# Moving the cross-partition reduction of the softmax sums behind the next load of V

### What is the reference?

```python
q = (inputs_q @ Wq).reshape(b, sq, H, HD) * (1.0 / np.sqrt(HD))     # 256 queries
k = (inputs_kv @ Wk).reshape(b, skv, H, HD)                         # 4096 keys
v = (inputs_kv @ Wv).reshape(b, skv, H, HD)
scores = jnp.einsum('bqhd,bkhd->bhqk', q, k)
attn = jax.nn.softmax(scores, axis=-1)
ctx = jnp.einsum('bhqk,bkhd->bqhd', attn, v).reshape(b, sq, H * HD)
return ctx @ Wo
...
x = x + _L0_xattn_ref(_layernorm(x), ctx_2048, Wq, Wk, Wv, Wo)      # then five further blocks
```

### What does the change do?

`add_sums(h - 1)` on GpSimd moves from chunk 0 of head h, where it came right behind `largest_score(h)`, to chunk 1 of head h, behind the `load_v` of that chunk.

```diff
                     if h and j == 0 and n != TAIL:
                         largest_score(h)
-                    if j == 0 and 0 < h < XH - 1:
+                    if j == 1 and 0 < h < XH - 1:
                         add_sums(h - 1)
```

### Where does the old version spend its time?

How to read it: one execution, slowest core, us unless ns; L and a number is a source line. 1 busy time by engine, 2 the same in 40 slices (tenths; PEclk the granted TensorE clock), 3 DMA queues, 4 the chain that set the end, 5 groups by cost and what they waited for, 6 DMA issues and landing times.

```text
span 1636.7 us, 23093 instructions
## 1 busy us (share of the span) xinstructions
PE 1596.5 (98%) x8798; PEld 1255.9 (77%) x8798; DVE 1171.8 (72%) x2127; ACT 728.1 (44%) x981; POOL 194.6 (12%) x247
## 2 busy tenths in 40 slices
PE   9999999999999999999999999999999999999998
PEld 7888888888888888878888887787857757545544
DVE  5556888888888888888888889999583762633333
ACT  4334554555445554454555546555341361322221
POOL 0001011010110101011010111111100072011110
PEclk9999999999999999999999999999999999999999
DMA  7876555565565555464554453334421517489994
GB/s 236 229 230 195 155 145 141 143 161 135 165 164 138 146 148 149 123 181 134 129 137 130 133 138 101 97 104 132 145 85 47 206 52 299 187 255 416 423 424 172
DMA packets 125660, 283.48 MB, mean 173 GB/s; under 512 B 7728, under 2 KB 83696, under 8 KB 119408
## 3 DMA queue, kind: packets, MB, share of 16 engines
q1 hardware_dynamic: 103248, 201.27, 37.6%
q0 software_dynamic: 22304, 80.75, 17.3%
HBM read 207.51 MB, written 74.48 MB: 172 GB/s over the span
## 4 chain that ended last, share of the span: by engine, by line
PE 51%; issue 34%; DVE 8%; POOL 3%; ACT 2%; DMA 2%; SPq 0%; POOLq 0%; DVEq 0%; ACTq 0%
PE bank L41 11%; PE bank L502 10%; PE bank L470 7%; PE bank L2328 5%; PE bank L526 2%; POOL v_back L1181 2%; PE bank L2367 2%; PE bank L1894 2%; PE bank L2353 2%; PE bank L525 1%; PE bank L1908 1%; DVE S L928 1%; DVE e_parts L960 1%; DMA v_back<-v_dram 1%; POOL esum_t L1203 1%
## 5 line engine op out<-in xcount | busy, mean ns | idle before, releaser
L502 PE MATMUL bank<-wv_parts,cT_hi 128*128 128x512 f32 x1024 | 333.6, 389 | 0.7 <-DMA wv_parts<-wv_dram 0.6
L502 PEld LDWEIGHTS bank<-wv_parts,cT_hi 128*128 128x128 f32 x1024 | 192.3, 188 | 40.8 <-DMA wv_parts<-wv_dram 1.0
L470 PE MATMUL bank<-cT_hi,wk_hi 128*128 128x512 f32 x512 | 201.4, 393 | 0.5 <-DVE cT_lo L856 0.3
L470 PE MATMUL bank<-cT_lo,wk_hi 128*128 128x512 f32 x512 | 200.1, 391 | 0.0
L470 PE MATMUL bank<-cT_hi,wk_lo 128*128 128x512 f32 x512 | 200.0, 391 | 0.0
L502 PE MATMUL bank<-wv_parts,cT_lo 128*128 128x512 f32 x512 | 199.3, 389 | 0.0
L702 ACT CAST e_parts<-S 128x1024 fp32r<-128x1024 f32 (+1 forms) x129 | 134.9, 1045 | 143.2 <-PE bank L526 137.3
L960 DVE TENSOR_TENSOR e_parts<-S,e_parts 128x1024 fp32r<-128x1024 f32 (+1 forms) x129 | 155.8, 1208 | 51.4 <-ACT e_parts L702 49.2
L693 ACT ACTIVATE S<-S 128x1024 f32<-128x1024 f32 (+1 forms) x129 | 136.0, 1054 | 121.5 <-DVE S L928 119.8
L879 DVE TENSOR_TENSOR mx<-mx,S 128x256 f32<-128x256 f32 x390 | 165.2, 424 | 26.7 <-ACT S L687 16.4
L949 DVE TENSOR_TENSOR esum<-esum,S 128x256 f32<-128x256 f32 x360 | 152.3, 423 | 9.5
(11 more groups left out here) (327 smaller groups left out, 2795.7 us busy)
## 6 DMA issues: line engine op xcount, KB each, us to landing
w<-in_w_moe SPq DMA_DIRECT2D x32, 2304.0 KB
v_dram<-v_out SPq DMA_DIRECT2D x112, 512.0 KB, 4.5
v_back<-v_dram POOLq DMA_DIRECT2D x110, 512.0 KB
ctx_nat<-in_ctx SPq DMA_DIRECT2D x8, 1024.0 KB, 5.2
ctx_raw<-in_ctxT SPq DMA_DIRECT2D x7, 1024.0 KB, 8.7
v_dram<-v_back SPq DMA_DIRECT2D x14, 512.0 KB, 4.8
v_late<-v_dram POOLq DMA_DIRECT2D x14, 512.0 KB
wv_parts<-wv_dram POOLq DMA_DIRECT2D x6, 1024.0 KB, 9.3
```

The costliest lines, as they stand in the source:

```text
L470: t = e.matmul(banks[b][:], l, r, start=(c == 0 and m == 0), stop=(c == DT - 1 and m == 2))
L502: t = e.matmul(banks[b][:], l, r, start=(c == 0 and m == 0), stop=(c == DT - 1 and m == 2))
```

### How fast was the old version?

| | |
|---|---|
| measured time, median of 3 (lowest, highest) | 1638.69 us (1638.4, 1640.04) |
| the profiled execution: time, span | 1638.69 us, 1636.7 us |
| TensorE busy | 1596.5 us, 98% |
| VectorE busy | 1171.8 us, 72% |
| ScalarE busy | 728.1 us, 44% |
| GpSimd busy | 194.6 us, 12% |
| 560 to 630 us (about one early head): TensorE, VectorE, GpSimd busy | 69.17, 59.85, 6.80 of 70 us |
| 1034 to 1086 us (one late head): TensorE, VectorE, GpSimd busy | 48.57, 47.87, 8.14 of 52 us |
| mean of one shift (L928), split of e (L960), split of k (L863), 256-wide addition into esum (L949) | 1226, 1208, 687, 423 ns |
| mean of one store of scores (L687) | 1011 ns |

### What was expected?

The prediction took TensorE, issuing almost without a gap, as tightest in the early heads and VectorE in heads 12 to 14. It added 18 + 0.6 + 13.5 = 32 us, giving 1671 us, between 1659 and 1684.

### Faster or slower?

The edit cost 3.6% of the run time.

The changed kernel takes 1698.96 us (median; 1697.85 to 1700.86), against 1639.37 us (1638.4 to 1640.31) for the kernel before on the same chip: ratio 1.0365, 95% interval 1.0347 to 1.0383. That is 60 us slower, where 32 were forecast, and above the upper end of the forecast range, 1684 us. The profiled execution spans 1696.5 us, before 1636.7 us.

A forecast was written before the change was run, and what follows sets the result against it.

The forecast's parts named there:

- the 0.3 us for each of heads 4 and 8: Heads 4 and 8: a second V unit (2.7 us) stands there, so they lose perhaps 0.3 us each.
- the 2.0 us for each of the other nine: Early heads with one V unit: scores of chunk 1 start 2.6 us late, and TensorE loses 2.0 us per head.
- What waits, and how long: Head 6: VectorE slips 4.5 us before overwriting esum; the copy of scores waits, so scores of chunk 1 start 2.6 us late.
- The same loss in all nine such heads, 18 us: Nine early heads: each loses TensorE 2.0 us, VectorE catching up afterwards in its gaps; 18 us together.
- Heads 12 to 14 lose 4.6 us each: Late heads, VectorE tighter: sum_e slips 5.3 us with a 2.70 us reduction; about 4.6 us reaches each end, 13.5 together.

### Why the prediction had the direction and missed the size

The main cause of the 60 us is that VectorE may not start the sums of a head before GpSimd has reduced those of the last one, and this reduction now stands behind a load of V that is issued only after the weighing of chunk 0. With the reduction left in its new place and only VectorE's wait taken away, by a copy of the sums, the kernel took 1646.35 us instead of 1699, 5.7 us over the kernel before. So the wait costs all but these 5.7 us, which are the copy and the overlap of the reduction with VectorE's work in its new place.

Two steps of the prediction failed, both in the early heads, 1 to 11: the 0.3 us for each of heads 4 and 8, which lost 8.2, and the 2.0 us for each of the other nine, which had no term for TensorE's clock and came to 3.1 on average. The late heads, 12 to 14, make no V units.

A *V unit* is the part of V for 128 keys and four heads: TensorE makes it, ScalarE and VectorE move it out of its bank into the buffer `v_out` (the eviction), and a transfer takes it from there to memory (the spill).

- **What waits, and how long: right.** The prediction said that VectorE would slip by 4.5 us at the first sum of an early head, and that the next head's scores of chunk 1 would start 2.6 us late because the store of scores waits for that sum. The trace has 4.5 and 2.8 us, with ScalarE's store as the releaser.
- **Loss of an early head with one V unit beside the wait, 2.0 us: near, where the clock held.** Heads 2, 6, 10 and 11 became 2.1, 2.1, 2.6 and 2.7 us longer.
- **The same loss in all nine such heads, 18 us: the term was too small, since it had no clock in it.** Measured are 27.9 us. In heads 1, 3, 5, 7 and 9 the granted clock fell from 1.00 (2.4 GHz) to 0.50 (1.2 GHz) behind the same 2.6 us wait, at once in head 1 and some 0.8 us after the wait in head 3; their matmuls of the scores then started every 0.21 us instead of 0.12, and the heads grew by 3.3 to 3.9 us. With the waits filled by matmuls that nobody needs, the clock stayed at 1.00, these five heads gave back 6.3 us, and all nine together lost 21.6. The Trainium skill, TensorE: Matmul & The Clock Gate, section "What's actually happening", says that a gate passes half or all of the pulses by how busy the array has been lately, and that it judges by a free-running window, so that where the work falls in it matters; the trace agrees, as the same wait was answered by the low clock in five of nine heads, and not at the same point behind it. What sets heads 1, 3, 5, 7 and 9 apart from the other four was not tested.
- **Heads 4 and 8 lose only 0.3 us, because a second V unit fills TensorE's wait: wrong, and the largest miss.** They lost 8.2 us each, 16.4 together, and with the change in these two heads alone the kernel was 15.8 us slower. The second unit does fill the wait at the scores of chunk 1. But both units pass through one buffer: ScalarE can evict the second only when the spill of the first has landed. Before, VectorE stood 4.3 us idle there, and the prediction let it catch up in its gaps. This gap was no slack: in head 4 the split of k behind it was ready at 439.3, just when the scores of chunk 2 started (439.38). Now the first eviction comes 4.0 us later in the head, the spill holds the second up for 6.27 us instead of 4.49, the second eviction and the scores of chunk 2 come 5.7 us later, and TensorE waits 5.4 us for them. Behind that its clock was 0.50 for some 5 us, in which 12 matmuls of scores and 8 of weighing took 5.3 us instead of 3.0. The 5.4 us and the 2.3 us, with the late weighing, are read from the trace; no run took one without the other, as no bank was free there to fill the wait. Part of the 5.7 us is a slower spill: from its issue to the second eviction it took 4.8 us instead of 3.7. That this is because the load of V is now issued with it (445.33 and 445.12; before 434.15 and 429.79) is an inference, since no run moved the load alone. All six kernels measured fit it: in heads 4 and 8 this time was 4.7 to 5.5 us where the load was issued 0.2 us behind the spill, and 3.7 to 3.9 us where it came 3 us or more behind it.
- **Heads 12 to 14 lose 4.6 us each, since VectorE is the tighter engine: right in the mechanism, and near in the sum partly by luck.** They lost 4.3, 5.4 and 4.7 us, 14.5 in all, and alone they made the kernel 13.9 us slower; the forecast wrote 13.5 (three times its 4.6 would be 13.8). It took the reduction at 2.70 us in heads 13 and 14, and it took 1.74, which by itself makes the wait about 1.0 us shorter. Against that, the matmuls before the load of V ran at the low clock in head 13, and the load came 9.56 us after the start of the head instead of 8.54. VectorE waited 4.45 us in head 12, 5.52 in head 13 and 4.88 in head 14.
- **The clock in heads 12 to 14: not in the forecast, and cheap.** It fell to 0.97, 0.97 and 0.94 (before 1.00, 1.00 and 0.97). With the waits filled, head 12 had the full clock again and kept its 56.31 us, and all three together gained 0.9 us.

The sum is 27.9 + 16.4 + 14.5 = 58.8 us, and 1 us more had gone by before head 1. Against the forecast of 32, the missing 27 are 16 in heads 4 and 8, 10 in the other early heads (6.3 of it the clock), and 1 in the late ones.

### What carries over to other kernels?

An idle stretch on an engine is slack only if what comes after it is early; look at when the next consumer starts. Here VectorE had 4.3 us of idle time on a chain with 0.1 us to spare. Where TensorE is the bound, a new wait can be dearer than its length: watch the granted clock of the stretch behind it, and whether TensorE or another engine sets the pace there. In this kernel the reduction that frees a single buffer belongs right behind the last sum, and not behind a load that waits for later work: that order is 60 us faster.

### What did the runs show of the hardware?

GpSimd's reduction over partitions and VectorE can slow each other down, and by how much depends on what meets. With VectorE idle the reduction takes 1.74 us (all 14 after the change). With the reduction in its new place and no wait for it, it took 2.34 us beside a shift and a split of e in the early heads, and this split 2.12 us instead of 1.22; in heads 12 to 14 it kept its 1.74 us, and the two additions beside it took 2.35 to 2.59 us instead of 1.41. In the kernel before, it took 1.87 us in heads 1 to 12, right behind another reduction, and the two shifts that began beside it in head 6 took 2.40 us, hardly more than the usual 2.35; in heads 13 and 14 it took 2.69 us. There it met the two shifts, in head 13 for 3.25 us against 2.35 after the change:

```profile
1034.85 3.25 DVE L928 TENSOR_TENSOR S<-S,mrow 128x1024 f32<-128x1024 f32 x2
```

```profile
1084.54 2.35 DVE L928 TENSOR_TENSOR S<-S,mrow 128x1024 f32<-128x1024 f32 x2
```

So the change took a conflict of 0.9 us out of heads 13 and 14, and waits of 5.5 and 4.9 us came in its place. The conflict had cost these heads nothing: the split of e behind the shifts started 5.3 us after the start of the head both before and after. The Trainium skill, SBUF — State Buffer, section "SBUF: two separate sides", says that among the engines only GpSimd and VectorE contend, for a pair of ports that they share; the trace agrees, with the 0.9 us on VectorE's shifts beside the reduction.
